# Short pieces of VectorE's chains placed state by state, with earlier gathers and another pace of expert blocks

### What is the reference?

```python
def step0(state, xt):                     # layer 0: s = sigmoid(r) * (v @ Wo.T)
    return xt + state * d, state          # r, v: mixes of x and the sum before it
def step1(h, inp):                        # layer 1: 16 states for each feature
    dt_t, B_t, C_t, x_t = inp
    A_bar = jnp.exp(dt_t[..., None] * A[None, :, None, :])
    h = A_bar * h + (dt_t * x_t)[..., None] * B_t[:, :, None, :]
    return h, jnp.einsum('bhdn,bhn->bhd', h, C_t)
...
x = L0_attn_x
xn = _layernorm(x)
x = x + _L0_attn(xn) * _silu(_L0_ffn(xn))     # 8 relu experts, best 2, and a shared one
xn = _layernorm(x)
x = x + _L1_attn(xn) * _silu(_L1_ffn(xn))     # 8 gelu experts, best 2, layer norm at the end
```

### What does the change do?

VectorE's stages with several dependent instructions are cut into pieces. A piece leaves its semaphore count behind (`leave`), and the next piece, some places later in the list, waits for it (`resume`); the arithmetic is the same. Stages carry a cost per engine (COST), and a search with backtracking (`put`) puts each piece at the first state whose added work stays under ROOM. Gathers are placed first and their weighing at least `flight` states behind them. The last two sequences of layer 1 are gathered into a buffer of their own (`nTs`) in place of slots of abar, and no longer wait for state 120. PACE is written out in groups of eight.

```diff
 AT = {
     "scatter": [2, 2, 1, 2],
-    "gather0": [38, 41, 46, 51],
-    "chain": [2, 6, 40, 44, 50, 56],
-    "route1": [6, 12, 50, 60],
-    "dt": [9, 22, 40, 56, 72, 88, 104],
-    "gather1": [84, 88, 92, 96, 116, 119, 122, 125],
-    "chain2": [88, 92, 96, 100, 120, 123, 126, 129],
-    "single": 4,
+    "flight": 1,
+    "landing": 2,
+    "gather0": [33, 34, 42, 46],
+    "chain": [0, 6, 20, 32, 36, 48],
+    "route1": [4, 11, 47, 54],
+    "dt": [10, 19, 36, 54, 71, 86, 99],
+    "gather1": [71, 78, 86, 90, 109, 113, 110, 114],
+    "chain2": [82, 87, 91, 94, 107, 115, 126, 120],
+    "single": 28,
 }
-PACE = "1211" * 19 + "1212" * 20
+PACE = "12111211121112111112111112111211121121112111211102212211022122110221221102212211022122110221221231101212311012123110121222120212221222"
+ROOM = {"DVE": 4.5, "ACT": 6.5, "POOL": 5.0}
+COST = {
+    "weigh_a": [("ACT", 1.6)], "weigh_a2": [("ACT", 1.6)], "tanh": [("ACT", 0.7)], "tanh2": [("ACT", 0.7)], "xn1": [("ACT", 2.0)],
...
+    "gather": [("POOL", 2.6)], "scatter": [("POOL", 2.6)], "power1": [("POOL", 1.1)], "power2": [("POOL", 1.1)],
+}
...
     def chain(b):
-        return [[("weigh_a", b)], [("weigh_b", b)], [("tanh", b)], [("x1", b), ("power1", b)], [],
-                [("nmr1", b), ("xn1", b)], [("x_store", b)], [("x1T", b)]]
+        return [(1, ("weigh_a", b)), (1, ("weigh_b", b)), (1, ("add_b", b)), (1, ("tanh", b)), (1, ("x1a", b)), (0, ("x1b", b)),
+                (1, ("x1", b)), (0, ("stats1", b)), (1, ("mean1", b), ("power1", b)), (1, ("nmr1", b), ("xn1", b)),
+                (1, ("x_store", b)), (0, ("x1T", b))]
 
     def chain2(b):
-        return [[("weigh_a2", b)], [("weigh_b2", b), ("power2", b)], [], [("nmr2", b), ("zn", b)], [], [("scale2", b)],
-                [("tanh2", b)], [("out", b)]]
+        return [(1, ("weigh_a2", b)), (1, ("weigh_b2", b)), (1, ("stats2", b)), (0, ("mean2", b), ("power2", b)), (2, ("nmr2", b), ("zn", b)),
+                (1, ("scale2", b)), (0, ("shift2", b)), (1, ("tanh2", b)), (1, ("out_a", b)), (0, ("out_b", b)), (1, ("out", b))]
...
+    def fits(t, stages):
+        return all(t not in load[e] or load[e][t] + w <= ROOM[e] + 0.01 or load[e][t] < 0.01 or t >= B * NS
+                   for e, w in work(stages).items())
+
+    def work(stages):
+        w = {}
+        for s in stages:
+            for e, n in COST.get(s[0], ()):
+                w[e] = w.get(e, 0) + n
+        return w
+
     def put(t, stages):
...
+        def place(i, first, held):
+            if i == len(stages):
+                return []
+            stage = stages[i][1:]
+            needs = work(stage)
+            for n in range(first, first + 40 if held is None else held + 4):
+                if not fits(n, stage):
+                    continue
+                extra.setdefault(n, []).extend(stage)
+                for e, k in needs.items():
+                    load[e][n] = load[e].get(n, 0) + k
+                now = n if held_by[i] else None if frees[i] else held
+                if now is not None or not clash():
+                    rest = place(i + 1, n + (stages[i + 1][0] if i + 1 < len(stages) else 0), now)
+                    if rest is not None:
+                        return [n] + rest
...
+        return place(0, t, None)
...
             if b >= 4:
-                put(AT["gather0"][b - 4], [[s] for s in gathers(0, b)])
-            put(max(t - 2, stored[b - 2]), [[("x_load", b)]])
+                g = put(max(AT["gather0"][b - 4], weighed[b - 2] + 1), [(1, s) for s in gathers(0, b)])
+                t = max(t, g[-1] + AT["flight"])
+            put(max(t - 2, stored[b - 2]), [(1, ("x_load", b))])
...
     for x in range(B):
-        put(AT["gather1"][x], [[s] for s in gathers(1, x)])
-        put(AT["chain2"][x] + 3, [[("f_load", x)]])
-        put(AT["chain2"][x], chain2(x))
+        t = AT["gather1"][x]
+        if x >= 1:
+            t = max(t, chained[x - 2] + 1) if 2 <= x < B - 2 else t
+        g = put(t, [(1, s) for s in gathers(1, x)])
+        at_beat = put(max(AT["chain2"][x], g[-1] + AT["flight"], ends[x % 2], gated[x - 1] - 6 if x else 0), chain2(x))
...
     yt = ([xin[i][:, :, :].rearrange("p (k j) d -> p k j d", k=K) for i in range(2)] +
-          [abar[:, 8 + 2 * i:10 + 2 * i, :].rearrange("p k (j d) -> p k j d", d=P) for i in range(2)])
+          [abar[:, 8 + 2 * i:10 + 2 * i, :].rearrange("p k (j d) -> p k j d", d=P) for i in range(2)] +
+          [nTs[:, 2 * i:2 * i + 2, :].rearrange("p k (j d) -> p k j d", d=P) for i in range(2)])
...
                 if r >= 2 * B - 2:
-                    pool.wait_ge(scan_made, B * NS - 8)
+                    pool.wait_ge(up_done, 2 * (max(m for m in range(len(UNITS)) if UNITS[m][0] == "shared") + 1))
...
+        def leave(ins, *stage):
+            ins.then_inc(dve_own, 1)
+            count[0] += 1
+            own[stage] = count[0]
+
+        def resume(*stage):
+            dve.wait_ge(dve_own, own[stage])
...
-        def first_out(b):
+        def first_gate(b):
             dve.wait_ge(tz_made, gathers_of(0, b) + 1)
             zb = z[b % 2]
-            step(dve.scalar_tensor_tensor(zb[:, :, :], tz[:, :, :], 1.0, zb[:, :, :], ALU.add, ALU.mult))
+            leave(dve.scalar_tensor_tensor(zb[:, :, :], tz[:, :, :], 1.0, zb[:, :, :], ALU.add, ALU.mult), "x1a", b)
+
+        def first_mixed(b):
+            zb = z[b % 2]
+            resume("x1a", b)
             dve.wait_ge(gm_taken, GM_USE["v_in", b] + 1)
...
```

More of the change, by code:

```diff
@@ L31 @@
     "scatter": [2, 2, 1, 2],
-    "gather0": [38, 41, 46, 51],
-    "chain": [2, 6, 40, 44, 50, 56],
[4 rows of a table removed]
-    "single": 4,
+    "flight": 1,
+    "landing": 2,
+    "gather0": [33, 34, 42, 46],
+    "chain": [0, 6, 20, 32, 36, 48],
[4 rows of a table added]
+    "single": 28,
 }
-PACE = "1211" * 19 + "1212" * 20
+PACE = "12111211121112111121112111211121121112111211102212211022122110221221102212211022122110221231101212311012123110121222120212221222"
 GM_STAGES = ("logits", "rank", "r_in", "v_in", "open", "x1T", "logits1", "dt", "set", "project")
 GM_HELD = {"logits": "route", "rank": "place", "logits1": "route1", "set": "lo"}
+ROOM = {"DVE": 4.5, "ACT": 6.5, "POOL": 5.0}
+COST = {
+    "weigh_a": [("ACT", 1.6)], "weigh_a2": [("ACT", 1.6)], "tanh": [("ACT", 0.7)], "tanh2": [("ACT", 0.7)], "xn1": [("ACT", 2.0)],
+    "x1T": [("ACT", 0.6)], "dt": [("ACT", 1.4)], "soft": [("ACT", 4.6)], "set": [("ACT", 0.6)], "project": [("ACT", 0.6)],
+    "zn": [("ACT", 2.0)], "gate": [("ACT", 0.3)],
+    "weigh_b": [("DVE", 1.7)], "add_b": [("DVE", 0.7)], "x1a": [("DVE", 1.0)], "x1b": [("DVE", 0.8)], "x1": [("DVE", 0.8)],
+    "stats1": [("DVE", 1.1)], "mean1": [("DVE", 0.8)], "nmr1": [("DVE", 0.2)], "dta": [("DVE", 1.7)], "dtu": [("DVE", 1.4)],
+    "lo": [("DVE", 0.7)], "route1": [("DVE", 1.6)], "index1": [("DVE", 1.4)], "mask1": [("DVE", 1.4)], "weight1": [("DVE", 0.2)],
+    "place": [("DVE", 1.6)], "open": [("DVE", 1.5)], "table2": [("DVE", 1.2)], "table3": [("DVE", 1.5)], "yslot": [("DVE", 1.5)],
+    "weigh_b2": [("DVE", 1.7)], "stats2": [("DVE", 1.1)], "mean2": [("DVE", 0.8)], "nmr2": [("DVE", 0.2)], "scale2": [("DVE", 1.2)],
+    "shift2": [("DVE", 0.8)], "out_a": [("DVE", 1.0)], "out_b": [("DVE", 0.8)], "out": [("DVE", 0.8)],
+    "gather": [("POOL", 2.6)], "scatter": [("POOL", 2.6)], "power1": [("POOL", 1.1)], "power2": [("POOL", 1.1)],
+}
 UNITS = units()
@@ L116, in plan @@
     go(("load", 0), ("load", 1), ("stats", 0), ("power", 0), ("stats", 1), ("power", 1), ("rows", 0), ("nT", 0), ("nT", 1), ("wvo",),
-       ("logits", 0), ("rows", 1), ("nT", 2), ("nT", 3), ("norm", 0), ("load", 2), ("route", 0))
+       ("logits", 0), ("rows", 1), ("nT", 2), ("nT", 3), ("norm", 0), ("load", 2), ("route", 0), ("index", 0), ("mask", 0))
     halves(2)
-    go(("rank", 0, 0), ("place", 0, 0), *scatters(0, 0)[0:3], ("logits", 1), *scatters(0, 0)[3:], ("route", 1))
+    go(("rank", 0, 0), ("place", 0, 0), *scatters(0, 0)[0:3], ("logits", 1), *scatters(0, 0)[3:], ("route", 1), ("index", 1), ("mask", 1))
     halves(1)
-    go(("rank", 0, 1), ("place", 0, 1), *scatters(0, 1), ("open", 0, 0), ("xT", 0), ("stats", 2), ("power", 2), ("xT", 1), ("norm", 1), ("load", 3))
+    go(("rank", 0, 1), ("place", 0, 1), *scatters(0, 1), ("open", 0, 0), ("table2", 0, 0), ("table3", 0, 0), ("xT", 0), ("stats", 2), ("power", 2), ("xT", 1), ("norm", 1), ("load", 3))
     for stages in (
@@ L129, in plan @@
     for stages in (
-            [*mix(3)], [("rows", 2), ("nT", 4)], [("norm", 2), ("nT", 5), ("r_in", 3)], [("v_in", 3)], [("logits", 2)], [("route", 2)],
+            [*mix(3)], [("rows", 2), ("nT", 4)], [("norm", 2), ("nT", 5), ("r_in", 3)], [("v_in", 3)], [("logits", 2)], [("route", 2), ("index", 2), ("mask", 2)],
             [("rank", 0, 2), ("place", 0, 2), *scatters(0, 2)], [("xT", 4)], [*mix(4)], [("r_in", 4)], [("v_in", 4), ("rows", 3)],
-            [("nT", 6), ("xT", 5)], [("nT", 7)], [("logits", 3)], [("route", 3)],
```

(186 more changed lines are left out.)

43 lines of the change are left out of this document (13 added, 30 removed).

### What does the profiler show before the change?

One profiled execution on the slowest core, in us unless ns is written; L12 is line 12 of the kernel. 1 busy time (PEld: TensorE's weight loads), 2 busy tenths in 40 slices (PEclk: granted clock), 3 DMA queues, 4 the chain that ended last, 5 costly groups with the idle time before them and its releaser, 6 DMA issues.

```text
span 957.4 us, 13578 instructions
## 1 busy us (share of the span) xinstructions
PE 680.0 (71%) x3700; PEld 565.0 (59%) x3700; DVE 634.4 (66%) x1411; ACT 466.4 (49%) x987; POOL 463.2 (48%) x405
## 2 busy tenths in 40 slices
PE   3877987998477897776846785995397687955101
PEld 2777887897256786665635665874286566732000
DVE  5646445410369995676666788797576898988584
ACT  1423553554467555342565568464365756822112
POOL 2464155003643356175644643576535665226772
PEclk9779998999589897788977898998599897965555
DMA  5223255677355464222534644653564665422111
GB/s 150 74 87 125 95 176 185 197 237 231 116 179 174 129 194 138 56 85 74 164 88 129 194 133 121 190 166 116 164 187 131 190 191 179 124 59 77 30 50 55
DMA packets 87874, 130.25 MB, mean 136 GB/s; under 512 B 12532, under 2 KB 63605, under 8 KB 87798
## 3 DMA queue, kind: packets, MB, share of 16 engines
q1 hardware_dynamic: 54786, 95.03, 33.0%
q10 hardware_dynamic: 24820, 17.56, 5.6%
q0 software_dynamic: 8192, 16.79, 5.5%
HBM read 83.20 MB, written 29.36 MB: 118 GB/s over the span
## 4 chain that ended last, share of the span: by engine, by line
PE 34%; DVE 21%; POOL 16%; issue 15%; ACT 7%; DMA 4%; SPq 2%; ACTq 0%; DVEq 0%; POOLq 0%
PE PY L634 11%; PE PH L624 11%; POOL y L1046 5%; POOL rows_in L1013 4%; POOL xin L1035 3%; POOL abar L1035 3%; DVE hb L1318 2%; DVE hb L1303 2%; DVE hb L1308 2%; PE GX L549 2%; PE GM L606 2%; ACT abar L885 2%; PE PB L656 2%; DVE st L1079 1%; PE GM L590 1%
## 5 line engine op out<-in xcount | busy, mean ns | idle before, releaser
L1046 POOL TENSOR_TENSOR y<-y,hb 128x512 f32<-128x512 f32 x120 | 155.8, 1298 | 176.6 <-DVE hb L1318 173.8
L805 ACT ACTIVATE hid<-PH,wst 128x256 f32<-128x256 f32 x368 | 151.6, 471 | 134.9 <-PE PH L624 132.8
L624 PE MATMUL PH<-xgT,wst 128*128 128x256 f32 x736 | 195.5, 414 | 24.0 <-ACT xgT L791 20.9
L634 PE MATMUL PY<-wst,hid 128*128 128x128 f32 x1472 | 194.0, 289 | 17.5 <-DVE yb L1243 17.5
L634 PEld LDWEIGHTS PY<-wst,hid 128*128 128x128 f32 x1472 | 189.8, 205 | 24.8 <-issue 19.3
L1013 POOL DMA_INDIRECT rows_in<-xr,slot x128 | 137.3, 1073 | 114.8 <-issue 67.7
L624 PEld LDWEIGHTS PH<-xgT,wst 128*128 128x128 f32 x736 | 150.3, 210 | 52.8 <-issue 30.9
L1308 DVE TENSOR_TENSOR_SCAN hb<-abar,hb 128x512 f32<-128x512 f32 x128 | 176.3, 1377 | 1.1
L656 PE MATMUL PB<-bc,pick 128*128 128x512 f32 x128 | 75.1, 587 | 98.5 <-DVE hb L1303 95.8
L1035 POOL DMA_INDIRECT xin<-rows_out,yslot x96 | 103.9, 1083 | 56.7 <-issue 49.4
L656 PEld LDWEIGHTS PB<-bc,pick 128*128 128x128 f32 x128 | 28.1, 220 | 132.2 <-DVE hb L1303 114.0
(11 more groups left out here) (194 smaller groups left out, 1010.6 us busy)
## 6 DMA issues: line engine op xcount, KB each, us to landing
wst<-in_ew SPq DMA_DIRECT2D x92, 578.0 KB, 4.0
bc<-hl SPq DMA_DIRECT2D x128, 128.0 KB, 2.5
xg<-rows_in SPq DMA_DIRECT2D x92, 128.0 KB
rows_out<-yb ACTq DMA_DIRECT2D x92, 128.0 KB, 2.9
rows_in<-zero SPq DMA_DIRECT2D x36, 128.0 KB, 1.7
rows_in<-xr,slot POOLq DMA_INDIRECT x128
xres<-in_x ACTq DMA_DIRECT2D x8, 256.0 KB, 3.9
x<-xres ACTq DMA_DIRECT2D x8, 256.0 KB, 3.3
```

The costliest lines, as they stand in the source:

```text
L624: last = pe.matmul(PH[h][:, i * BLOCK:(i + 1) * BLOCK], w_first(w, 2 * h + i), x, start=True, stop=True)
L634: last = pe.matmul(PY[:, j * P:(j + 1) * P], hid[m % 2][c][:, j * P:(j + 1) * P], w_second(w, c), start=c == 0, stop=c == C - 1)
L805: last = act.activation(hid[m % 2][c][:, :], PH[h][:, i * BLOCK:(i + 1) * BLOCK], ACT.Relu if layer0(m) or m not in ORD else ACT.Gelu, bia ...
L1046: pool.tensor_tensor(y[b % 2][:, :], y[b % 2][:, :], hb[t % HST][:, :], ALU.add).then_inc(y_sum, 1)
```

### How fast was the old version?

| what | value |
|---|---|
| median of 3 executions | 965.26 us (954.54 to 969.62) |
| profiled execution, its own time | 959.21 us |
| its span | 957.4 us |
| mean granted TensorE clock | 0.834 of full speed |
| TensorE matmuls busy | 680.0 us (71%) |
| VectorE busy | 634.4 us (66%) |
| ScalarE busy | 466.4 us (49%) |
| GpSimd busy | 463.2 us (48%) |

### What did the forecast say?

The prediction took the states for a ring through all engines, waiting on VectorE's in-order list. Its terms gave 965 - 30 - 10 - 18 = 907 us, stated as 910 us because some waits would move; range 880 to 948 us.

### What happened to the run time?

New time over old: 0.9653, so faster.

The changed kernel takes 927.7 us (924.83 to 931.85) against 964.3 us for the kernel before (the median of four executions by now): a ratio of 0.9653, 95% interval 0.9616 to 0.969. That is 37 us less. The profiled execution spans 923.0 us, 34.4 us less than the 957.4 us of before; the granted clock is 0.847 (0.834 before).

A forecast was written before the change was run, and what follows sets the result against it.

The forecast's parts named there:

- waits that move: Whole kernel: some waits would move elsewhere, so the summed 907 us was stated as 910 us.
- Gathers further ahead should remove nearly all of VectorE's 36.5 us before the weighing: VectorE before z: gathers 4 to 10 states ahead remove nearly all of 36.5 us in 9 waits; 30 us counted.
- Shorter pieces should shorten TensorE's waits before PB: Between states: shorter VectorE pieces cut a tenth of TensorE's 95.8 us of waiting for VectorE's product; 10 us counted.
- The end should be 18 us shorter: Behind the last scan: last two sequences gathered before, leaving sum, projection and short end, 17 us of 35; 18 us fewer.
- the way in which the forecast said the change could make the kernel slower: GpSimd: early gathers await last block, sums queue, hb buffers run out; 10 us lost per 4 gathers, 987 us; slower 0.06.

### Why was the prediction right in its direction and wrong in its terms?

**The main cause.** Short pieces of VectorE and early gathers with a fitting pace pay together. With the pieces alone in the old surroundings the kernel took 950.2 us (ratio 0.9868), with early gathers and the new pace but the pieces together 946.5 us (0.988), with neither 956.5 us (0.9923), with both 927.7 us (0.9653; ratios are to the kernel before on the same chip). Each by itself gains no more than the noise, 0.55% and 0.43%; both together gain 2.7%, and the remaining 0.8% comes with the new places of the chains. A state is a ring through the engines, and what ends last in it differs from state to state; taking one kind of hold away leaves the others. The scans took 621.8 us with both, 638.6 with pieces alone, 635.9 with pieces together, 645.2 with neither and 644.7 before the change. That the two help each other is measured; that it is because they stand in one ring is argued from the traces and not shown by a run.

**Direction and size.** The forecast was 910 us in a range of 880 to 948; the time is 927.7 us. The sum took 58 us off 965 and called it 55 for waits that move; 37 us came. That the time still lies well inside the range is in part luck: two terms were too large, one was too small and one was missing. The steps one by one:

- *Gathers further ahead should remove nearly all of VectorE's 36.5 us before the weighing, counted as 30 us.* The wait did fall, to 9.0 us, but the gathers are only part of why, and the price was too high: with six gathers put back to their old leads the wait was 20.4 us and the kernel took 937.9 us, 1.1% or some 11 us more. With late gathers, the old pace and the pieces together the wait was 9.5 us, and the kernel took 956.5 us: a short wait there bought little. Part of what was won came back as waits of VectorE for GpSimd's sum, 34.7 us in place of 14.5; with the gathers late again these were 24.7 us.
- *Shorter pieces should shorten TensorE's waits before PB, counted as 10 us.* This term was too small beside the rest of the change: with the pieces put together the kernel took 946.5 us, 2.3% or some 22 us more. In the old surroundings it was worth 0.55%, 5 to 6 us (956.5 against 950.2). The row it was read from is wrong as well: TensorE's wait before PB rose from 95.8 to 108.0 us while the time fell. Only its longest part fell, from 11.2 to 7.3 us. A total of waits was taken for a price. What the pieces save is seen from scan to scan: over one pair of states 15.13 us with the pieces of two chains together, 12.68 us with them spread.
- *The end should be 18 us shorter.* It is 9.5 us shorter (29.2 in place of 38.7 us behind the last scan's start). The forecast counted one sum, the projection and a short end, 17 us. But the last gather still stood behind the last scan at 896.33 us and four sums of 5.49 us together behind it, so the projection began at 902.8 us, 9.0 us behind the scan's start; and the end behind it was not short, 20.2 us in place of 21.7 before, since the last sequence is weighed only after ScalarE has copied the projection. With the last two sequences gathered late again the end took 35.3 us, the last 16 states 2.3 us less, and the kernel 930.9 us, 0.6% more: the early gathers themselves are worth less than the end shows.
- *The pace had no term.* With the old pace alone the kernel took 941.6 us, 1.6% more. With it a gather came too early: GpSimd stood 15.1 us before a gather whose blocks were not yet written, and VectorE stood 10.5 us for the sums behind it. This is the way in which the forecast said the change could make the kernel slower, a gather that stands on GpSimd until the last block is written and holds the sums behind it, at one gather in place of four; with the new pace the last of these blocks stands one state ahead of the gather in the list, with the old pace one state behind it.
- *The terms were added.* They are not independent, as the four kernels under the main cause show: undone one by one, early gathers, short pieces, the gathers of the last two sequences and the pace cost 1.1 + 2.3 + 0.6 + 1.6 = 5.6%, and the whole change is worth 3.5%.

What stays open: which chain's pieces matter most was not tried, and the pace was not tried by itself with the pieces together. With the pieces put together the places of all other stages stayed as they were made for short pieces, so that run may be dearer than a list made for long ones. Part of what the two do together may lie in the scans, which were longer where GpSimd's sum ran beside them; no run separates it.

### What carries over to other kernels?

Where several engines walk one list in order, price a stage by the time over the beats of the loop that it touches, two or more, since a piece that leaves one beat stands in another, and not by the total of the waits that name it: here one total rose by 12 us while the kernel got 37 us faster. Cut long chains into pieces, move their inputs ahead and fit the producers' pace in one change, and judge them together: here neither side alone was clear of noise, and both gained 2.7%. Before an indirect gather is moved forward on a queue that also carries the loop's own work, look where its last producer ends; a gather too early stops the loop behind it.

### What did the runs show of the hardware?

Some of VectorE's scans take up to 2.8 us in place of the median of 1.215 us, and GpSimd's sum runs beside them. After the change 16 of the 128 scans are longer than 1.35 us, and a sum runs beside all 16; before it is 32, and a sum runs beside 31. One of them in the timeline of the changed kernel:

```profile
885.53 2.68 DVE L1420 TENSOR_TENSOR_SCAN hb<-abar,hb 128x512 f32<-128x512 f32 x1
885.85 1.27 POOL L1108 TENSOR_TENSOR y<-y,hb 128x512 f32<-128x512 f32 x1
```

Here the sum keeps its 1.27 us, and the scan is 2.68 - 1.215 = 1.47 us longer. The Trainium skill, page "SBUF — State Buffer", section "Who interferes with whom", says that a VectorE instruction with two inputs in SBUF contends with a GpSimd instruction that reads SBUF, and that the order of issue decides which of the two is blocked. The trace agrees that the two contend. The order cannot be read from the starts: here the scan starts 0.32 us before the sum and is the longer one, while a scan that starts at 753.86 us, 0.19 us before a sum, keeps its 1.21 us and the sum takes 2.11 us. Over all 128 scans the mean is 1.335 us after the change and 1.377 before (median 1.219), so the excess is an estimated 128 x 0.120 = 15 us after and 128 x 0.158 = 20 us before: some 5 us of the gain may lie in scans that met fewer sums. With late gathers, the old pace and the pieces together the same estimate is 26 us (mean 1.417 us, median 1.217). This was not isolated.
